# A four-layer graph network on one core: the node phases between the edge passes rebuilt

## The diff under test

Mean and variance come from the statistics instruction of VectorE, window by window, instead of four full-width instructions; scaling and shifting also go window by window. Instructions on different windows no longer wait for each other. In phase 2 the projection is also made transposed, ScalarE scales it by 0.2, VectorE takes the maximum, and the attention scores are products of it with a matrix of attention columns; exponentials are taken from PSUM. In phase 1 the two weight matrices are one wide product, and in phase 2 the degree is a column of the product with W2. Pieces are the upper halves of the f32 words instead of rounded casts. The copy of the normalised rows into x moves from VectorE to ScalarE. In phases 3 and 4 the sums of the dense windows are added after the normalising instead of between its instructions, and in phase 3 two piece copies move to ScalarE. Below is the core of the diff.

```diff
...
-ADDS_AFTER = {3: ((3, 6, 12), (2, 5)), 4: ((2, 6, 9, 12, 13), ())}
+ADDS_AFTER = {3: ((0, 1, 2), (3, 4)), 4: ((0, 1, 2, 3, 4), ())}
...
-        w1a = sb("w1a", [P, HID])
+        w12 = sb("w12", [P, HID + F])
...
+        wide = banks[0:WIN, 2:5, :].rearrange("p a n -> p (a n)")[:, 0:CH * 2 * F].rearrange("p (j n) -> p j n", j=CH)
+        five = banks[:, 5:7, :]
+        fives = five[0:WIN, :, :].rearrange("p a n -> p (a n)")[:, 0:CH * F].rearrange("p (j f) -> p j f", j=CH)
+        projected = flat(p0).rearrange("p (j n) -> p j n", n=P)[:, 0:CH, 0:WIN]
+        scores = banks[0:WIN, 7, 0:CH * 2 * HEADS].rearrange("p (j a h) -> p j a h", j=CH, a=2)
+
+        def high(t, wd):
+
+            return t.bitcast(BF16).rearrange("p j (f two) -> p j f two", two=2)[:, :, 0:wd, 1]
...
-                step(pool.tensor_tensor(left[:, :, :], tabs[:, :, 0:wd], part[0], ALU.subtract))
-                step(pool.tensor_copy(part[1], left[:, :, :]))
-                step(pool.tensor_tensor(left[:, :, :], left[:, :, :], part[1], ALU.subtract))
-                step(pool.tensor_copy(part[2], left[:, :, :]))
+                step(pool.tensor_tensor(left[:, :, :], tabs[:, :, 0:wd], high(tabs, wd), ALU.subtract))
+                step(pool.tensor_copy(part[1], high(left, wd)))
+                step(pool.tensor_tensor(part[2], left[:, :, :], high(left, wd), ALU.subtract))
...
             def exponentials(c):
 
                 act.wait_ge(s_scores, c + 1)
-                act.activation(small[:, 6, :], small[:, 4, :], ACT.Exp).then_inc(s_exp, 1)
-                act.activation(small[:, 7, :], small[:, 5, :], ACT.Exp, scale=-1.0).then_inc(s_exp, 1)
+                for a, sign in ((0, 1.0), (1, -1.0)):
+                    act.activation(small[:, 6 + a, :].rearrange("p (j h) -> p j h", j=CH), scores[:, :, a, :], ACT.Exp,
+                                   scale=sign).then_inc(s_exp, 1)
+
+            def keep_rows(c):
 
                 hold(act, "act", s_tab[2], c + 1)
-                for to in (parts[2][:, bass.ds(c * CH, CH), 0:TABW[2]], acc[:, bass.ds(c * CH, CH), 0:TABW[2]]):
-                    to_sbuf(to, tabs[:, :, :]).then_inc(s_first, 1)
-
-            def node_chunk(n, c, between=(), more=False):
+                to_sbuf(parts[2][:, bass.ds(c * CH, CH), 0:TABW[2]], high(tabs, TABW[2])).then_inc(s_first, 1)
+                to_sbuf(acc[:, bass.ds(c * CH, CH), 0:TABW[2]], tabs[:, :, :]).then_inc(s_first, 1)
+
+            def node_chunk(n, c, between=(), more=False, last=None):
 
                 if more:
                     copy_sums(n, c + 1)
+                roots = 2 if n == 4 else 1
+                if n == 4:
+
+                    act.wait_ge(s_var[n], c * 2 + 1)
+                    act.activation(small[:, 5, 0:CH], small[:, 4, 0:CH], ACT.Sqrt).then_inc(s_root[n], 1)
+
+                act.wait_ge(s_var[n], c * roots + roots)
+                act.activation(small[:, 5, 0:CH], mean_var[:, :, 1], ACT.Sqrt, bias=eps[:, 0:1]).then_inc(s_root[n], 1)
+                if last is not None:
+                    exponentials(last)
                 for j in between[0:2]:
                     counts_to_bf16(n - 1, c + 2, j)
-                roots = 2 if n == 4 else 1
-                if n == 4:
-
-                    act.wait_ge(s_var[n], c * 2 + 1)
-                    act.activation(small[:, 5, 0:CH], small[:, 4, 0:CH], ACT.Sqrt).then_inc(s_root[n], 1)
-                    for j in between[2:3]:
-                        counts_to_bf16(n - 1, c + 2, j)
-
-                act.wait_ge(s_var[n], c * roots + roots)
-                act.activation(small[:, 5, 0:CH], small[:, 0, 0:CH], ACT.Sqrt, scale=1.0 / F, bias=eps[:, 0:1]).then_inc(s_root[n], 1)
                 if n < 4:
                     transposed_x(n, c)
+                    if n == 2:
+                        act.wait_ge(s_ownt, c + 1)
+                        act.activation(lownT[:, :, :], projected, ACT.Identity, scale=0.2).then_inc(s_fifth, 1)
+                    to_sbuf(x[:, bass.ds(c * CH, CH), :], xn[:, :, :]).then_inc(s_kept, 1)
                 if n in (1, 3):
 
                     act.wait_ge(s_tabfree[n], c + 1)
                     if n == 1:
-                        act.wait_ge(s_tprod, c + 1)
                         act.wait_ge(s_ysplit, c + 1)
-                        frm = flat(p1)[0:WIN, 0:CH * HID].rearrange("p (j f) -> p j f", j=CH)
-                    else:
-                        act.wait_ge(s_prod[n], c + 2)
-                        frm = both[:, :, 1, :]
-                    to_sbuf(tabs[:, :, 0:TABW[n]], frm).then_inc(s_tab[n], 1)
-                for j in between[2 if n < 4 else 3:4]:
+                    act.wait_ge(s_prod[n], c + 2)
+                    to_sbuf(tabs[:, :, 0:TABW[n]], wide[:, :, 0:HID] if n == 1 else wide[:, :, F:2 * F]).then_inc(s_tab[n], 1)
+                if n == 3:
+                    wd = TABW[n]
+                    part = [parts[n][:, bass.ds(c * CH, CH), m * wd:(m + 1) * wd] for m in range(2)]
+                    act.wait_ge(s_tab[n], c + 1)
+                    to_sbuf(part[0], high(tabs, wd)).then_inc(s_first, 1)
+                    act.wait_ge(s_rest, c + 1)
+                    to_sbuf(part[1], high(rest, wd)).then_inc(s_first, 1)
+                for j in between[2:4]:
                     counts_to_bf16(n - 1, c + 2, j)
 
...
+                for j in range(CH):
+                    if n == 1:
+                        last = pe.transpose(win(five, j)[0:WIN, :], sT[:, j, 0:WIN], ident[:, :])
+                    else:
+                        last = pe.matmul(wide[:, j, 0:F + 1], sT[0:HID + 1, j, 0:WIN], w2b[:, :], start=True, stop=True)
+                last.then_inc(s_mprod[n], 1)
             def node_chunk(n, c, between=(), more=False):
 
                 if more:
                     use_sums(n, c + 1)
-                for j in between[0:3]:
+                for j in between[0:2]:
                     dense_window(n - 1, c + 1, j)
                 transpose_x(n, c)
-                for j in between[3:4]:
+                for j in between[2:3]:
                     dense_window(n - 1, c + 1, j)
 
                 pe.wait_ge(s_xts[n], c + 2)
+                if n == 2:
+                    for j in range(CH):
+                        last = pe.matmul(win(p0, j)[:, 0:WIN], wg[:, :], xT[:, j, 0:WIN], start=True, stop=True)
+                    last.then_inc(s_ownt, 1)
                 pe.wait_ge(s_prod_read[n], c + 1)
+                for j in range(CH):
+                    if n == 2:
+                        last = pe.matmul(win(five, j)[0:WIN, :], xT[:, j, 0:WIN], wg[:, :], start=True, stop=True)
+                    else:
+                        last = pe.matmul(wide[:, j, 0:(HID + F if n == 1 else 2 * F)], xT[:, j, 0:WIN],
+                                         w12[:, :] if n == 1 else w3[:, :, :].rearrange("p a f -> p (a f)"),
+                                         start=True, stop=True)
+                last.then_inc(s_prod[n], 1)
+                if n == 2:
+                    pe.wait_ge(s_low, c + 1)
+                    pe.wait_ge(s_exp, c * 2 + 2)
+                    for j in range(CH):
+                        last = pe.matmul(scores[:, j, :, :].rearrange("p a h -> p (a h)"), lownT[:, j, :], att_cols[:, :],
+                                         start=True, stop=True)
+                    last.then_inc(s_scores, 1)
+                for j in between[3:5]:
+                    dense_window(n - 1, c + 1, j)
...
-                def step(ins):
+                def step(ins, settled=True):
                     taken[0] += 1
                     ins.then_inc(done, 1)
-                    dve.wait_ge(done, c * STEPS[n][part] + taken[0])
-                    if between and taken[0] in ADDS_AFTER[n][part]:
-                        between((0, len(ADDS_AFTER[n][0]))[part] + ADDS_AFTER[n][part].index(taken[0]))
+                    if settled:
+                        dve.wait_ge(done, c * STEPS[n][part] + taken[0])
 
                 return step
 
...
-            def normalise(n, c, between=None):
+            def normalise(n, c, between=None, middle=None):
 
                 taken = [0]
-                step = steps_of(n, 0, c, between, taken)
+                step = steps_of(n, 0, c, taken)
...
                 if n == 2:
 
                     dve.wait_ge(s_mprod[n], c + 2)
-                    step(dve.tensor_scalar(col(0), p1[0:WIN, 1, 0:CH], 1.0, None, ALU.max))
+                    step(dve.tensor_scalar(col(0), wide[:, :, F], 1.0, None, ALU.max))
                     step(dve.reciprocal(col(1), col(0)))
-                    step(dve.tensor_tensor(tb[:, :, :], wide(p2), each(1), ALU.mult))
+                    for j in range(CH):
+                        step(dve.scalar_tensor_tensor(tb[:, j, :], wide[:, j, 0:F], col(1)[:, j:j + 1], bc[:, j, :],
+                                                      ALU.mult, ALU.add), j == CH - 1)
                     dve.sem_inc(s_mread[n])
```

(128 more changed lines are left out.)

73 lines of the change are left out of this document (31 added, 42 removed).

## What the kernel has to compute

```python
def _layernorm(x, axis=-1, eps=1e-05):
    m = jnp.mean(x, axis=axis, keepdims=True)
    v = jnp.var(x, axis=axis, keepdims=True)
    return (x - m) / jnp.sqrt(v + eps)
...
# L1 (node part)
msg = jnp.concatenate([input_gate_embedding[src], edge_reg_embedding], axis=1)
h = jax.nn.leaky_relu(msg @ W1.T, negative_slope=SLOPE)
summed = jax.ops.segment_sum(h, dst, num_segments=n_nodes)
...
mean_nbr = summed / jnp.maximum(deg, 1.0)[:, None]
concat = jnp.concatenate([input_gate_embedding, mean_nbr], axis=1)
return jax.nn.leaky_relu(concat @ W2.T + b2, negative_slope=SLOPE)
...
# L2: h in 4 heads of 32
h = (x @ W.T).reshape(N, H, D)
...
hl = jax.nn.leaky_relu(h, negative_slope=NEG_SLOPE)
s_src = jnp.einsum('nhd,hd->nh', hl, att[:, :D])
s_dst = jnp.einsum('nhd,hd->nh', hl, att[:, D:])
scores = s_src[src] + s_dst[dst]
e = jnp.exp(scores)
denom = jax.ops.segment_sum(e, dst, num_segments=N)
w = e / (denom[dst] + EPS)
msg = h[src] * w[:, :, None]
...
# L3
agg = jax.ops.segment_sum(x[edge_index[0]], edge_index[1], num_segments=x.shape[0])
proj = jax.nn.relu(jnp.concatenate([x, agg], axis=1) @ W + b)
norm = jnp.maximum(jnp.linalg.norm(proj, axis=-1, keepdims=True), EPS)
return proj / norm
```

## Where the time went without the edit

| | us |
|---|---|
| time, median of 3 runs (lowest, highest) | 2313.27 (2310.77, 2317.02) |
| the profiled execution's own time | 2311.63 |
| span of its trace | 2309.8 |
| PE busy in the span | 1676.1 |
| DVE (VectorE) busy | 1473.2 |
| ACT (ScalarE) busy | 947.7 |
| POOL (GpSimd) busy | 1477.0 |

### Profiler output for the unedited kernel

The page is one execution under the profiler, slowest core; times in us unless marked ns, Lnnn a source line. Parts: engine busy times, 40 slices in busy tenths (PEclk is TensorE's granted clock), DMA queues, the critical chain, the costliest instruction groups (busy, mean ns, idle before and its releaser), DMA issues.

```text
span 2309.8 us, 48075 instructions
## 1 busy us (share of the span) xinstructions
PE 1676.1 (73%) x12015; PEld 1341.7 (58%) x12016; DVE 1473.2 (64%) x3941; ACT 947.7 (41%) x2267; POOL 1477.0 (64%) x1502
## 2 busy tenths in 40 slices
PE   3677676666666666666888888888888885298597
PEld 2555554445554445545667676777767675176486
DVE  8555555555555555556677777777777777745557
ACT  6555555555555555552122222222222222364162
POOL 6777777777777777764777777777777771310011
PEclk9888888888888898886898989898999995599798
DMA  5222222222222222221333333333333320000000
GB/s 184 77 78 77 77 78 77 77 76 77 77 78 77 77 75 78 77 72 26 63 63 65 62 64 62 65 61 65 61 66 62 66 57 9 23 6 11 12 6 22
DMA packets 205273, 143.54 MB, mean 62 GB/s; under 512 B 129765, under 2 KB 181129, under 8 KB 205115
## 3 DMA queue, kind: packets, MB, share of 16 engines
q0 software_dynamic: 58016, 103.25, 18.6%
q1 hardware_dynamic: 146683, 38.33, 7.4%
q10 hardware_dynamic: 544, 1.61, 0.2%
HBM read 134.82 MB, written 8.25 MB: 62 GB/s over the span
## 4 chain that ended last, share of the span: by engine, by line
POOL 34%; issue 28%; PE 13%; DVE 13%; DMA 6%; ACT 4%; DVEq 1%; POOLq 0%; ACTq 0%; PEldq 0%; PEld 0%; SPq 0%
POOL early L452 20%; POOL turns L452 13%; PE banks L962 6%; DMA turns<-table_msg,idx 3%; DMA early<-table_x,idx 3%; DVE late L1427 2%; PE banks L819 2%; PE banks L910 2%; ACT turns L575 2%; DVE shared L1416 1%; PE banks L1022 1%; DVE turns L1433 1%; DVE shared L1230 1%; DVE shared L1219 0%; DVE shared L1218 0%
## 5 line engine op out<-in xcount | busy, mean ns | idle before, releaser
L452 POOL DMA_INDIRECT early<-table_x,idx x784 | 765.0, 976 | 249.1 <-issue 234.1
L452 POOL DMA_INDIRECT turns<-table_msg,idx x637 | 618.3, 971 | 196.9 <-issue 188.9
L910 PE MATMUL banks<-acc,late 125*128 125x240 bf16 x3675 | 461.2, 286 | 124.2 <-DVE turns L1436 109.0
L910 PEld LDWEIGHTS banks<-acc,late 125*128 125x128 bf16 x3675 | 376.3, 106 | 168.3 <-DVE late L1427 73.3
L819 PE MATMUL banks<-turns,early 128*128 128x200 bf16 x2352 | 283.7, 280 | 261.9 <-DMA early<-table_x,idx 261.9
L819 PEld LDWEIGHTS banks<-turns,early 128*128 128x128 bf16 x2352 | 223.1, 109 | 325.1 <-DMA early<-table_x,idx 317.7
L811 PE MATMUL banks<-late 128*125 128x500 bf16 x784 | 309.2, 472 | 55.8 <-issue 31.9
L1427 DVE TENSOR_SCALAR late<-srow,nodes 125x384 bf16<-125x384 f16 x1225 | 318.3, 328 | 47.5 <-issue 46.0
L1322 DVE TENSOR_TENSOR counts<-counts,banks 125x625 f32 x196 | 157.8, 805 | 287.9 <-PE banks L819 284.2
L1302 DVE TENSOR_SCALAR late<-iota,turns 128x626 bf16<-128x626 f16 x784 | 262.6, 399 | 116.2 <-issue 63.9
L534 ACT ACTIVATE idx<-indices 128x4 int32 (+1 forms) x392 | 77.2, 197 | 554.7 <-DVEq L1475 552.3
(11 more groups left out here) (176 smaller groups left out, 2019.2 us busy)
## 6 DMA issues: line engine op xcount, KB each, us to landing
early<-table_x,idx POOLq DMA_INDIRECT x784
turns<-in_ea_t SPq DMA_DIRECT2D x196, 64.0 KB
turns<-in_src SPq DMA_DIRECT2D x49, 224.0 KB
turns<-table_msg,idx POOLq DMA_INDIRECT x637
table_x<-late SPq DMA_DIRECT2D x5, 420.0 KB
x<-in_x_windows SPq DMA_DIRECT2D x5, 320.0 KB, 7.0
acc<-in_x_t SPq DMA_DIRECT2D x1, 1562.5 KB, 8.6
table_att<-shared SPq DMA_DIRECT2D x5, 288.8 KB
```

The source lines that it names most:

```text
L452: pool.indirect_dma_start(rows[:, b, k, 0:TABW[l]] if l > 0 else xrows[:, b, k, :, :].rearrange("p m f -> p (m f)"), None, tables[l].ap(), ...
L910: last = pe.matmul(picked[t], srchot[:, w, t, :], ypieces[:, w, :], start=(w == 0), stop=(w == NW - 1))
```

## Measured

New time over old: 0.9873, so faster.

The kernel after takes 2283.54 us (median; 2280.37 to 2285.83), the kernel before 2312.02 us: a ratio of 0.9873, with an interval of 0.9852 to 0.9895. The kernel became 28.5 us faster, which is clear of the noise; the forecast was 50.

The account below looks back on a forecast made before the run. GpSimd's gathers pace the untouched edge passes, so only some 330 us of node phases and dense passes can move. Node phase 2 -27, first -6, third -16, last pass -1: in all -50 us, 2263 us, 2243 to 2281 likely.

Parts of the forecast that it names:

- The forecast for the phase: Node phase 2: first to last normalised chunk 66 us becomes 46, the tail 24 becomes about 17; sum -27 us.
- The step that ScalarE would pace: Node phase 2: VectorE falls to about 10 us a chunk, so ScalarE paces at about 11.4 us, with two function-table switches.
- The step that failed: Node phase 1: chunks every 8.81 us; VectorE falls to about 7, ScalarE's order takes about 8; with shorter GpSimd tail -6 us.
- The third phase: A chunk of about 30 us falls to about 26.5, TensorE nearly full; last chunk's tail 3 us shorter; sum -16 us.
- The slow casts: Third phase: slow piece casts go from VectorE, which helps make TensorE nearly full at about 26.5 us a chunk.
- a shorter normalising: Third phase: normalising done in one stretch, which with the casts gone leaves TensorE nearly full at about 26.5 us a chunk.
- The last pass: Last dense pass: one unbroken 103.28 us of TensorE stays; its tail gives -1 us.
- The sums deferred behind the normalising: Last dense pass: banks held up some 8 us in each of four chunks, earlier gains eaten: about 2340 us; slower 0.03.
- The edge passes: About 40 to 1044 and 1096 to 1909 us: paced by GpSimd's gathers, not touched by the change.
- A five-fold small instruction for 5 x 0.29 us: VectorE, counted in node phase 2: five-fold small instructions cost about 5 x 0.29 us, not the 0.83 of a full-width one.

## Review

### Why the prediction was wrong

The direction was right, the size was not: 50 us were forecast, 28.5 came, and the 2283.54 us lie above the range of 2243 to 2281. With 2% as the line between faster and the same, a gain of 1.3% is the same, which had been given a chance of 0.04.

**What made the kernel faster** is node phase 2, 23.2 of the 26.1 us between the two profiled spans, and it did so because instructions left VectorE's chain. VectorE paced that phase at 18.62 us a chunk; afterwards the order of ScalarE's queue paces it at 13.2. With the attention scores alone back on VectorE the phase took 87.5 us instead of 80.9, with the statistics and the scaling alone undone 85.9, with both 91.9 against 104.1 before. So scores and statistics are 11 us. The other 12 are, as the traces read, the merged instructions, the copy of x moved to ScalarE and the shorter stalls beside GpSimd; no run took these apart.

The forecast for the phase was -27, and its nearness is in part luck. From the first normalised chunk to the last it had 46 us, and the trace has 50.9; for the tail from there to the dense pass 17, and the trace has 19.4. The 3.4 us that the head, from the first copy of sums to the first normalised chunk, got shorter (14.1 to 10.7) were not in the sum. The step that ScalarE would pace named the right engine but took 11.4 us a chunk: it counted two table switches, and the trace has three loads of 1.28 us a chunk, one of them at the head of each turn of ScalarE's loop, as the trace of the kernel before already had. With that loop written out the phase fell by 1.9 us, to 79.1, until a second loop, through the score products and TensorE's order, held it at 12.5 us a chunk.

**The step that failed** is node phase 1: -6 us forecast, +4.1 measured. The prediction took a single step of 8.81 us for the period, where the mean was 8.25, and put ScalarE's loop at about 8 us with no longer wait for the product in it; the mean became 9.2. The change makes W1 and W2 one product of 208 columns, and the table copy now waits for all of them: 3.85 us against 2.40, both at a granted clock of 0.50. Before, the second product ran behind the first, off the path. With the product taken apart again, the phase fell from 55.9 to 47.9 us and the kernel from 2283.54 to 2271.94 us. The scaling by windows is a second part: with it and the statistics undone, and the wide product kept, the phase took 52.0 us. Phases and dense passes missed their forecasts by 17.8 us in the profiled executions; phase 1 holds 10.1 of these, and the wide product 8.0.

**The third phase** gave -12.5 us, not -16. The tail of the last chunk, forecast 3 us shorter, got 3.6 us shorter (from the last reduction to the first cast of the last pass, 23.3 to 19.7); the rest gave -8.9, not -13. The slow casts did leave VectorE, but they (3.03 us where the same cast took 0.56 elsewhere) were not slow in themselves: GpSimd's cast of counts ran at the same time. In the kernel after, that cast starts when a chunk's last window is summed on TensorE (2061.49), and so beside the last add of the chunk (2062.08), which took 2.34 us instead of 0.29. With GpSimd's casts given to ScalarE the add was back at 0.29, TensorE nearly full at 24.2 us a chunk, and the stage 11.7 us shorter. The Trainium skill, page "SBUF — State Buffer", section "Who interferes with whom", says that a VectorE instruction with two SBUF inputs contends with a GpSimd instruction that reads SBUF. The traces agree: the add has both inputs in SBUF and was held, the reduction beside the same cast reads PSUM and took 0.57 us as ever. The cast of the kernel before has one input in SBUF and was held as well, so two inputs are not the only case here. Undoing statistics and scaling cost this stage 6.5 us, so they helped it, as the forecast of a shorter normalising had it; the new place of the adds was not tried by itself.

**The last pass** was right: 104.35 us of TensorE against 103.28, and a tail behind it of 13.5 us against 15.1, so that the stage came out at -0.6 us where -1 was forecast. The sums deferred behind the normalising, named as the danger, did not hold it up. The edge passes, held to be untouched, run the same work; their 6 us in the profiled executions are taken for spread.

**A five-fold small instruction for 5 x 0.29 us** was mixed. The statistics instruction took less, since five behind each other need 1.07 us. Five scalings with two columns of operands took 1.37 us beside a resting GpSimd, as counted, but 1.81 to 2.40 us where GpSimd was at work, and the full-width multiply that they replace takes 0.83. In phase 1, undoing statistics and scaling together made the phase 3.9 us shorter.

### What to carry to other kernels

Before two products are merged, ask who waits for the first of them: a wide product saves instructions and lengthens the wait of whoever needed only its first columns. A stall beside another engine belongs to the overlap and not to the instruction that shows it; here, with the stalled casts taken away, the add that came to stand beside GpSimd's cast was stalled in their place. When a chain is shortened, take its period as a mean over all chunks, count the loop that will pace next in full, with every table load and every place in its engine's order, and count the second loop behind it: here two of them lay 0.7 us apart.

### What the runs showed of the hardware that was not expected

The statistics instruction over 125x128 f32 shows 280 ns each, and five of them stand in 1.07 us, 0.21 each: without waits between them they overlap. The instruction that subtracts and multiplies by two columns takes 341 ns for the same 128 columns in the last phase and 383 in the mean of the first three, against 292 for an add of two tiles.

A table load of 1.28 us stands ahead of a plain copy at the head of ScalarE's loop and is gone when the loop is written out: the load came with the loop and not with the function. The next activation starts 0.01 us after the load ends (1957.30 + 1.28, then 1958.59).

In the first dense pass, after about 2.25 us in which TensorE stood idle and five transposes, the granted clock of the next 25 matmuls was 0.71 to 0.78 in three chunks (5.45 to 5.88 us) and 1.00, the higher level of 2.4 GHz, in one (4.21 us). With GpSimd's casts given to ScalarE TensorE stood 0.31 us at most, and it was 1.00 in all four.
